# Decoder layer: product rows added by transposes, x put from xT, new queues and banks

## What was changed

All rows of z are added by TensorE into the accumulator, by matmuls in transpose mode, and x1 is put into the same accumulator from its transpose in z. The residual x of both batches is put from xT in the same way, so x is no longer loaded. x2 of both batches is put into the down accumulator ahead of the down products. The first loads come out of one array in a new order, with the three rope tables apart from the other constants; q0b, k0b and v0 are split into hi and lo, as all later weights are. Values and rotated q and k have three slots a batch. The PSUM banks are dealt out anew, and the orders of all engines and of the loads are new: in the last two steps the two batches are interleaved.

```diff
-ROWS_TURNED = (0, 2)
...
-WHOLE_NAMES = ["q0a", "q0b", "k0a", "k0b", "v0"]
-SPLIT_NAMES = ["o0"]
+WHOLE_NAMES = ["q0a", "k0a"]
+SPLIT_NAMES = ["q0b", "k0b", "v0"]
...
-    ps_qk = bank[2:4]
+    ps_qk = [bank[i] for i in (0, 2, 3, 0, 2, 1, 3, 0, 2, 3, 2, 1, 3, 2, 1, 2)]
...
             def put_x(b):
-                nc.tensor.matmul(ps_r[b], ident, x_tok[:, b], start=True, stop=False)
+                for k in range(BLK):
+                    mm = nc.tensor.matmul(ps_r[b][:, k * P:(k + 1) * P], xT_raw[:, k, b], ident, start=k == 0, stop=False,
+                                          is_transpose=True)
+                mm.then_inc(x_seeded, 1)
...
             def put_x1_back(b):
-                pe.wait_ge(x1_set, b + 1)
-                clear_u_bank(b)
-                nc.tensor.matmul(ps_n[b][:, DIM:], ident, x1[b], start=True, stop=False)
+                pe.wait_ge(x1_put, b + 1)
+                for k in range(BLK):
+                    row = z[b][:, k, GDIM].rearrange("p g c -> p (g c)")
+                    nc.tensor.matmul(ps_n[b][:, DIM + k * P:DIM + (k + 1) * P], row, ident, start=k == 0, stop=False,
+                                     is_transpose=True)
             def add_rows(b):
-                for r in range(ROWS_TURNED[b]):
+                pe.wait_ge(upper, b + 1)
+                pe.wait_ge(last_made, b + 1)
+                pe.wait_ge(lower, b + 1)
+                for r in range(GDIM):
                     for k in range(BLK):
                         row = z[b][:, k, r].rearrange("p g c -> p (g c)")
-                        nc.tensor.matmul(ps_n[b][:, DIM + k * P:DIM + (k + 1) * P], row, ident, start=False, stop=False)
+                        mm = nc.tensor.matmul(ps_n[b][:, DIM + k * P:DIM + (k + 1) * P], row, ident, start=False,
+                                              stop=r == GDIM - 1 and k == BLK - 1, is_transpose=True)
+                mm.then_inc(rows_added, 1)
-            def turn_u(b):
...
-            def add_x(b):
-            def add_x2(b):
-            def sum_products(b):
...
# loads, SyncE
+            load("q0a")
+            load_first("xT", ...)
             load("k0a")
-            sp.dma_start(consts, consts_d).then_inc(consts_in, 16)
             load("q0b")
+            load_first("waves", waves, waves_in)
             load("k0b")
             load("v0")
...
# TensorE, from the last units of attention on (new order)
+            put_x1_back(0)
             out_proj(6)
-            mix(7, 6)
-            turn_u(0)
+            add_rows(0)
             out_proj(7)
             turn_x2(0)
+            put_x2(0)
+            turn_x1(1)
             shared_gate_up(0)
-            turn_x1(1)
             gate_up(0, 0)
             gate_up(0, 1)
+            put_x1_back(1)
+            add_rows(1)
             gate_up(0, 2)
             turn_h(0, 0)
-            put_x1_back(1)
             gate_up(0, 3)
+            turn_x2(1)
+            add_down(0, 0)
             turn_h(0, 1)
-            add_rows(1)
-            turn_u(1)
...
# VectorE, the same stretch (new order)
             last_products(0)
             upper_products(0, 0, GDIM)
-            sum_products(0)
-            set_o_lo(N - 1)
+            set_o_lo(7)
+            set_lo("gs")
             moments_of("x2", 0, ps_n[0][:, DIM:])
+            moments_of("x1", 1, ps_r[1])
             normalise("x2", 0, x2[0], ps_n[0][:, DIM:]).then_inc(x2_set, 1)
+            normalise("x1", 1, x1[1], ps_r[1]).then_inc(x1_set, 1)
             set_x2T_lo(0)
+            upper_products(1, 0, GDIM)
+            find_top(0)
+            last_products(1)
+            place_top(0)
             set_shared_h(0)
             set_probs(0)
...
# VectorE, before attention's rows are full (new order)
             cross(2)
+            set_lo("v0")
             rotate(1)
+            set_lo("q1")
             scale(2)
             rotate(2)
+            set_lo("k1")
```

More of the change, by code:

```diff
@@ L60 @@
 H_GROUPS = [[(0, 3), (3, 7), (7, 9)], [(0, 3), (3, 7), (7, 8), (8, 9)]]
-H_READY = [[2, 4, 5], [2, 4, 5, 6]]
+H_READY = [[1, 3, 4], [1, 3, 4, 5]]
 PIECES = [[(0, 2), (2, 4), (4, 6), (6, 8)], [(0, 2), (2, 4), (4, 6), (6, 7), (7, 8)]]
-GATED_BEFORE = (0, len(PIECES[0]) + 1)
-TURNED_BEFORE = (0, len(H_GROUPS[0]))
 DOWN_PIECES = [slice(0, 4), slice(4, EXPERTS + 1)]
-WHOLE_NAMES = ["q0a", "q0b", "k0a", "k0b", "v0"]
-SPLIT_NAMES = ["o0"]
-SPLIT_NAMES += [t + str(hg) for hg in range(1, HEAD_GROUPS) for t in "qkvo"]
+FIRST_COLUMNS = {}
+for _name, _columns in (("xT", BLK * LOCAL * SEQ), ("q0a", WIDE), ("k0a", WIDE), ("waves", 3 * SEQ), ("q0b", WIDE), ("k0b", WIDE),
+                        ("v0", BLK * WIDE)):
+    _at = max((end for _, end in FIRST_COLUMNS.values()), default=0)
+    FIRST_COLUMNS[_name] = (_at, _at + _columns)
+WHOLE_NAMES = ["q0a", "k0a"]
+SPLIT_NAMES = ["q0b", "k0b", "v0"]
+SPLIT_NAMES += [f"o{i}" for i in range(HEAD_GROUPS)]
+SPLIT_NAMES += [t + str(hg) for hg in range(1, HEAD_GROUPS) for t in "qkv"]
 SPLIT_NAMES += ["gs"] + [f"g{e}" for e in range(EXPERT_PAIRS)] + [f"d{i}" for i in range(len(DOWN_PIECES))]
@@ L133, in program @@
     w_end = keep.offset
-    for i in range(RING):
+    for i in range(WO_BUFS):
         wo.append(keep.joined(f"wo{i}", HEADS_AT_ONCE))
+    wo.append(wo_late)
     gu_hi, gu_lo, gu_raw = keep.split("gu", [P, BLK, GU_COLS])
@@ L145, in program @@
     rot_at = keep.offset
-    rot = keep("rot", [P, RING * 2 * HEAD_PAIRS, 2, LOCAL, SEQ])
+    rot = keep("rot", [P, sum(HELD) * 2 * HEAD_PAIRS, 2, SEQ])
     z = [Map(nc, at)(f"z{b}", [P, BLK, GDIM + 1, GROUPS, GDIM]) for b, at in enumerate((kv_at, rot_at))]
@@ L151, in program @@
     crossed = [keep(f"crossed{i}", [P, 2, LOCAL * SEQ]) for i in range(2)]
-    v = [[keep(f"v{i}_{b}", [P, WIDE]) for b in range(LOCAL)] for i in range(RING)]
+    v = [[keep(f"v{b}_{i}", [P, WIDE]) for i in range(HELD[b])] for b in range(LOCAL)]
     prob = [keep(f"prob{i}", [P, HEADS_AT_ONCE, SEQ]) for i in range(2)]
@@ L243, in weights, with slot_of @@
         return gu_hi[:, :, at], gu_lo[:, :, at], gu_raw[:, :, at]
+    def slot_of(hg, b):
+        return sum(HELD[:b]) + hg % HELD[b]
     def rotated_of(i, t, j, half):
         hg, b = UNITS[i]
-        slot = (hg % RING) * 2 * HEAD_PAIRS + 2 * (j // 2) + "qk".index(t)
-        return rot[j % 2 * HALF:(j % 2 + 1) * HALF, slot, half, b]
+        slot = slot_of(hg, b) * 2 * HEAD_PAIRS + 2 * (j // 2) + "qk".index(t)
+        return rot[j % 2 * HALF:(j % 2 + 1) * HALF, slot, half]
     def pairs_from(i):
@@ L259, in load @@
                 kind, i = name[0], name[1:]
[L260 to L263, removed]
+                if name in FIRST_COLUMNS:
+                    at, end = FIRST_COLUMNS[name]
+                    src = first_d[:, at:end]
+                elif kind in "qkv":
+                    src = {"q": w_q, "k": w_k, "v": w_v}[kind][int(i) - 1]
                 elif kind == "o":
@@ L280, in load, with load_first @@
                 sp.dma_start(weights(name)[2], src).then_inc(raw_in[name], 16)
+            def load_first(name, to, landed):
+                at, end = FIRST_COLUMNS[name]
+                sp.dma_start(to, first_d[:, at:end]).then_inc(landed, 16)
             def store(b):
@@ L301, in _ @@
             load("k1")
-            sp.dma_start(ctxT, ctxT_d).then_inc(ctx_x_in, 16)
             load("v1")
+            sp.dma_start(consts, consts_d).then_inc(consts_in, 16)
             load_toe(0)
-            sp.dma_start(x_tok, x_d).then_inc(ctx_x_in, 16)
+            load("q2")
             load("k2")
-            load("q2")
+            load("o1")
+            sp.dma_start(ctxT, ctxT_d).then_inc(ctx_in, 16)
+            load("g0")
             load_toe(1)
-            load("o1")
+            load("q3")
             load("v2")
+            load("k3")
             load("o2")
-            load("k3")
-            load("q3")
-            load("gs")
[L315 to L319, removed]
+            load("v3")
+            load("g2")
+            load("o0")
+            load_toe(2)
+            load("g1")
+            load("d1")
+            load("gs")
             load_toe(3)
-            load("d1")
-            load("g2")
+            load("d0")
             load("g3")
-            load("d0")
             load("o3")
@@ L342, in wake @@
                 for _ in range(WAKE_PRODUCTS):
-                    nc.tensor.matmul(ps_y[:, 0:P], zeros, zeros, start=True, stop=True)
+                    nc.tensor.matmul(bank[6][:, 0:P], zeros, zeros, start=True, stop=True)
             def project_qk(n):
@@ L437, in out_proj @@
                 pe.wait_ge(o_hi, i + 1)
-                both = wo[hg % RING][0]
-                first = i == FIRST_OF_BATCH[b] and not X_PUT[b]
+                both = wo[hg][0]
                 for j in range(HEADS_AT_ONCE):
                     for a in range(2):
-                        nc.tensor.matmul(ps_r[b], oT[i % 2][0][:, j * P:(j + 1) * P], both[:, j, a],
```

(268 more changed lines are left out.)

473 lines of the change are left out of this document (155 added, 318 removed).

## The program it belongs to

```python
q, k, v = x @ w_aq, x @ w_ak, x @ w_av               # 16 heads of 128, DIM = 256
p = softmax(rope(q) @ rope(k).T / 128 + causal)
x1 = ln(x + (p @ v) @ w_ao)
kv[i, j] = ctx[i] * ctx[j]                           # 32 groups of 8 channels, along the tokens
y[i, j] = causal_conv(kv[i, j], ssm_kernel) + D * kv[i, j]
x2 = ln(x1 + sum_i(y[i, j] * x1[i]))
shared = silu(x2 @ sg) * (x2 @ su) @ sd              # and the best 2 of 8 experts
out = ln(x2 + shared + sum_e(expert_e(prob_e * x2)))
```

## Where the time went without the edit

| | before |
|---|---|
| measured time | 129.04 us (129.03 to 129.99) |
| profiled execution | 129.13 us |
| span of its slowest core | 127.3 us (others from 123.5) |
| PE busy | 112.6 us (88%) |
| DVE busy | 96.4 us (76%) |
| ACT, POOL busy | 57.5 us, 59.0 us |
| chain that ended last | PE 59%, DVE 20%, issue 9%, DMA 7% |

### One profiled run, no edit

The page is one execution under the profiler, slowest core; times in us unless marked ns, Lnnn a source line. Parts: engine busy times, 40 slices in busy tenths (PEclk is TensorE's granted clock), DMA queues, the critical chain, the costliest instruction groups (busy, mean ns, idle before and its releaser), DMA issues.

```text
span 127.3 us, 2277 instructions; the slowest of 8 cores (123.5 to 127.3 us)
## 1 busy us (share of the span) xinstructions
PE 112.6 (88%) x792; PEld 99.8 (78%) x792; DVE 96.4 (76%) x248; ACT 57.5 (45%) x147; POOL 59.0 (46%) x72
## 2 busy tenths in 40 slices
PE   6993998999999999999999999697289996999960
PEld 6872865699899998899899999596269885987950
DVE  0206785898979989898999837789969998766831
ACT  4100307907933698371279384876013342126600
POOL 0000162999997880739329861674923400100001
PEclk9999689999999999999999999999955999999998
DMA  3989989996798940008895000000000000000101
GB/s 62 135 215 396 339 312 264 221 314 239 251 233 183 371 174 0 0 5 252 269 364 191 0 0 0 5 5 0 0 0 0 0 0 0 5 0 0 41 0 41
DMA packets 8122, 15.55 MB, mean 122 GB/s; under 512 B 560, under 2 KB 4272, under 8 KB 8112
## 3 DMA queue, kind: packets, MB, share of 16 engines
q1 hardware_dynamic: 8112, 15.42, 40.1%
HBM read 15.16 MB, written 0.26 MB: 121 GB/s over the span
## 4 chain that ended last, share of the span: by engine, by line
PE 59%; DVE 20%; issue 9%; DMA 7%; ACT 1%; SPq 1%; POOL 1%; POOLq 0%; DVEq 0%; ACTq 0%
PE bank L398 7%; DMA consts<-in_consts 7%; DVE u L1023 5%; PE bank L368 5%; PE bank L442 5%; PE bank L370 5%; PE bank L369 4%; PE bank L424 4%; PE bank L366 4%; PE bank L464 4%; PE bank L446 3%; PE bank L335 3%; DVE z L1003 2%; PE bank L465 2%; PE bank L337 2%
## 5 line engine op out<-in xcount | busy, mean ns | idle before, releaser
L910 DVE TENSOR_TENSOR crossed<-bank,consts 128x512 f32<-128x512 f32 x16 | 11.0, 690 | 9.3 <-DMA consts<-in_consts 5.1
L1228 POOL TENSOR_TENSOR wq_lo<-wq_raw,wq_hi 128x1024 fp32r<-128x1024 f32 x3 | 7.1, 2374 | 16.0 <-ACT wq_hi L715 16.0
L1233 POOL TENSOR_TENSOR prob<-prob,rinv 128x512 f32<-128x512 f32 x8 | 9.3, 1160 | 11.2 <-DVE rinv L943 11.2
L732 ACT ACTIVATE prob<-prob,nmax 128x128 f32<-128x128 f32 x32 | 12.4, 391 | 4.4 <-DVE nmax L937 4.4
L1243 POOL TENSOR_TENSOR kv<-ctxT 128x128 f32<-128x128 f32 (+7 forms) x32 | 11.4, 398 | 0.0
L916 DVE TENSOR_TENSOR bank<-bank,consts 128x512 f32<-128x512 f32 x16 | 11.2, 698 | 0.3
L926 DVE TENSOR_TENSOR rot<-bank,crossed 128x512 f32<-128x512 f32 x16 | 11.0, 690 | 0.4
L937 DVE CUSTOM_DVE_ANT_0 prob<-bank,consts 128x128 f32<-128x128 f32 x32 | 7.4, 286 | 4.0 <-PE bank L398 4.0
L398 PEld LDWEIGHTS bank<-rot 64*128 64x128 f32 x128 | 7.8, 187 | 2.6 <-DVE rot L926 1.4
L442 PE MATMUL bank<-wo_both,oT_hi 128*128 128x256 f32 x64 | 9.8, 298 | 0.0
L398 PE MATMUL bank<-rot 64*128 64x128 f32 x128 | 9.3, 285 | 0.5 <-DVE rot L926 0.5
(11 more groups left out here) (129 smaller groups left out, 337.3 us busy)
## 6 DMA issues: line engine op xcount, KB each, us to landing
wv_raw<-in_w_v SPq DMA_DIRECT2D x4, 512.0 KB, 8.9
wo_raw<-in_w_o SPq DMA_DIRECT2D x4, 512.0 KB, 8.7
gu_raw<-in_gu SPq DMA_DIRECT2D x4, 512.0 KB, 10.2
wq_raw<-in_w_q SPq DMA_DIRECT2D x3, 512.0 KB, 5.3
wk_raw<-in_w_k SPq DMA_DIRECT2D x3, 512.0 KB, 4.4
toe<-in_toe SPq DMA_DIRECT2D x2, 640.0 KB, 7.7
toe<-in_toe SPq DMA_DIRECT2D x2, 384.0 KB, 10.4
down_raw<-in_down SPq DMA_DIRECT2D x1, 640.0 KB, 7.8
```

Of the source, the lines that this page charges most:

```text
L732: e = nc.scalar.activation(prob[i % 2][:, j], prob[i % 2][:, j], ACT.Exp, bias=nmax[i % 2][:, j:j + 1], scale=-1.0, accum_out=rsum[i % 2][ ...
L910: nc.vector.tensor_tensor(to, at, sines.unsqueeze(2).to_broadcast([P, 2, LOCAL, SEQ]), ALU.mult).then_inc(cross_set, 1)
L1228: nc.gpsimd.tensor_tensor(lo, raw, hi.bitcast(F32), ALU.subtract).then_inc(lo_set[name], 1)
L1233: nc.gpsimd.tensor_tensor(p, p, r, ALU.mult).then_inc(normed, 1)
```

## Measured

New time over old: 1.0986, so slower.

| | before | changed |
|---|---|---|
| timed executions, median | 138.76 us (10) | 142.4 us (10) |
| ratio (see below), with its 95% interval | | 1.0986 (1.0912 to 1.106) |
| span, median of the cores that kept their clock | 125.7 us (8 cores) | 130.6 us (44 cores) |
| the repeat on another chip: span, same kind of cores | 126.3 us (54) | 131.6 us (22) |
| the repeat: times | 129.4 to 130.7 us | 134.1 and 135.5 us |

The kernel is then some 4% slower, about 5 us, and this is what is explained.

What follows compares the result with a forecast made beforehand. It took TensorE as the bound from 24 to 78 us, with gains where TensorE waits for DVE: 2.7 + 1.5 + 1.0 - 0.7, 4.5 us off 129.0, gives 124.5 us, 8 times in 10 from 120.5 to 127.8.

Steps and rivals of the forecast that it cites:

- From 24 to 78 us TensorE is busy nearly all the time, so it pays only if TensorE gets less work.: Attention, 24 to 78 us: waits removed there do not show at the end; TensorE's work stays about as much as before.
- the start that was counted as no gain and up to 2 us either way: Start: q0b and k0b products, 5.42 us, get shorter, but splitting loads DVE and POOL during rotations; no gain, 2 us either way.
- The way to a slower time that was named, 131 us by added splitting on DVE near the start.: Attention: near 4 us of added DVE splitting delays rotations, TensorE idles, its clock falls: 131 us; slower by over 1% 0.07.
- 2.7 us for batch 0's reduction.: Batch 0's rows: sixteen transposes at 1.8 us replace the 4.14 us reduction and 0.41 us turning, near 2.7 us off the path.
- the 1.8 estimated: Batch 0's rows: sixteen transposes on TensorE take 1.8 us, estimated from four that took 0.44 us.
- 1.5 us from a clock that holds.: Around batch 0's reduction and the next 8 us, granted 0.53 and 0.61: gap mostly filled, clock should hold, 1.5 us more.
- 1 us for batch 1 and the mixed batches.: Batch 1 loses a 2.82 us reduction for twelve more transposes, 1.3 us; TensorE can fill with either batch; 1 us gained.
- 0.7 us given back by the new order.: Batch 0's x2 normalisation and probabilities queue behind batch 1's work, so come little earlier, near 100 us; 0.7 us lost.

## Review

### Why the prediction was wrong

The main cause: the new orders put POOL's splits of weights beside DVE's additions to toe, its cast of q3 and its row products, and DVE stands still in these while POOL reads SBUF. With six such splits of POOL cut to one column, and DVE's work untouched, the median span fell from 130.6 to 122.0 us; with POOL filling zeros in their places instead, so that it was occupied but read nothing, it was 123.1. The kernel before has 125.7. It is held too, as its trace shows (a cast of 528 columns took 2.27 us beside a split), but less: its additions to toe took 5.6 us and its two groups of row products 2.06 and 1.95, where the changed kernel took 10.1, 4.70 and 4.09. What it would gain from the same cut was not measured.

- **"From 24 to 78 us TensorE is busy nearly all the time, so it pays only if TensorE gets less work."** This step failed, and with it the start that was counted as no gain and up to 2 us either way. It took DVE's durations as fixed. DVE was near its limit in that stretch, and on core 0 its busy time from 12 to 62 us went from 44.7 to 48.8 of 50 us. The sixteen additions to toe took 10.1 us in all instead of 5.6, a cast of 1024 columns 2.05 us where others of the same size took 0.68, and x1 of batch 0 came 6.4 us late, while TensorE, waiting, worked 46.5 of these 50 us instead of 49.4.
- **The way to a slower time that was named, 131 us by added splitting on DVE near the start.** The time was on that side, and the engine was right. The added work was the smaller part: with four of those splits cut, some 5 us of DVE's work, the median span fell by 1.0 us only and the last rotation came some 2 us earlier, while the additions to toe still took 9.7 to 10.2 us on cores 4 to 7.
- **2.7 us for batch 0's reduction.** Too much, even without the rest of the change. Done alone in the kernel before, the rows by transposes took 2.1 us off the median span (125.7 to 123.6), both batches together. The reduction was gone and sixteen transposes took 1.91 us, near the 1.8 estimated, but the normalisation of x2 behind them then waited 1.78 us for POOL, which had a split to end first; that wait was not in the sum. In the changed kernel the upper products in front of them took 4.70 us instead of 2.06, since POOL splits g1 under them; from x1 to the moments of x2 batch 0 needed 10.4 us against 10.0 before.
- **1.5 us from a clock that holds.** Wrong. TensorE waited 2.6 us for the held products, was then granted 0.58, and sixteen transposes took 3.36 us where 1.8 were counted. With POOL's splits of g1 and d0 moved away from the products they took 1.97 us. With the rows by transposes alone in the kernel before, core 0 kept a granted clock of 1.00, but on cores 4 to 7 it still fell to 0.57 to 0.85 between 92 and 96 us, behind the wait for POOL.
- **1 us for batch 1 and the mixed batches.** About right: from the moments of batch 0's x2 to the end of the last normalisation core 0 took 33.0 us before and 31.4 after, although batch 1's upper products were held too (4.09 us; the two parts took 1.95 before).
- **0.7 us given back by the new order.** Too little, by what it named: batch 0's probabilities, behind batch 1's products, were counted near 100 us and were ready at 106.8 on core 0, 97.8 before. How much of the end this cost was not taken apart.

The Trainium skill, in "SBUF — State Buffer", section "Who interferes with whom", says that VectorE (DVE) and GpSimd (POOL) share a pair of SBUF ports that one instruction holds to its end, and that a VectorE instruction with two SBUF inputs contends with a GpSimd instruction that reads SBUF, not with one that only writes. The trace agrees in both halves: the products of 192 columns, both inputs in SBUF, went from 370 to 1624 ns (means of two) beside POOL's splits, and three additions to toe kept their 0.87 us beside its fills.

What stays open is the rest in attention. With POOL's six splits cut, x1 of batch 0 still came later than in the kernel before: by 1.2 us in the median of the eight cores (79.9 against 78.6 us), by 3.5 on core 0. The rope tables that land 0.95 us later and the added DVE work are candidates, and were not taken apart. Nor was it tried to arrange POOL's and DVE's orders so that none of their SBUF instructions meet.

### What to carry to other kernels

When an order of instructions is made anew, look at what stands beside what on DVE and POOL, not only at each engine's sum: a DVE instruction that reads two SBUF operands, or casts SBUF to SBUF, can be held until the POOL instruction it meets ends (here 2.05 us for a cast of 0.68). Read the time of the same instruction before and after, on several cores; where it grows with no change of size, look for what runs beside it. Moving the POOL instruction helps only if it does not meet another of that kind: two splits moved off the row products here held a cast instead. A part of a change that is a clear gain (here the rows by transposes) is best timed alone before it is shipped with a new order.

### What was not expected of the hardware

A fill by POOL, which reads nothing, still held a cast of DVE: with fills in place, the cast of k3 that began at 39.80 us, in the midst of a fill that ran to 40.57, took 1.31 us and not 0.68, while the additions to toe beside fills were not held. The hold goes the other way as well: the fill from 37.23 us, which met DVE's cast of q3, took 1.44 us and not 0.95. And the size of DVE's instruction did not matter to the hold: with DVE's early splits cut to one column, that of q2 took 0.15 us on one core and 1.72 on another, where it met a split of POOL and ended with it.
